# One block of the first chunk gathered by GpSimd in front of its other gathers, instead of picked on TensorE; later places for the last chunk's rows

### What is the reference?

```python
idx = x + OFFSETS                       # 2048 x 24
e = emb[idx]                            # 2048 x 24 x 32
z = e.mean(axis=2)
A = relu(relu(z @ se_w1.T) @ se_w2.T)
v = e * A[:, :, None]
def _bilinear(t):
    p = (einsum('bpe,pef->bpf', t[:, I_IDX, :], bl_W) + bl_b) * t[:, J_IDX, :]
    return p.reshape(t.shape[0], -1)
concat_p = concatenate([_bilinear(e), _bilinear(v)], axis=1)
h = _bn_relu(concat_p @ w1 + b1, g1, be1)   # normalised over all samples
h = _bn_relu(h @ w2 + b2, g2, be2)
return sigmoid((h @ w3 + b3).squeeze(1))
```

### What does the change do?

Chunk 0's block 5 is no longer picked. GpSimd gathers it, in front of the blocks of chunks 1 to 3, after one more small add for its row numbers; TensorE transposes it behind the pick of block 4. The table, parts and one-hot matrices of block 5 go. All later blocks keep their order in GpSimd's list, one place further on, and the buffers and counts are renumbered. For chunk 3 the rows steps move from groups 34 and 50 of chunk 2 to 36 and 53, the hidden layer, gates and first split by two groups. The places for chunks 1 and 2 stay.

```diff
+PICKED = 5
-ROWS_AT = ((8, 20, 44), (8, 24, 46), (12, 34, 50))
-HIDDEN_AT = (48, 50, 54)
+ROWS_AT = ((8, 20, 44), (8, 24, 46), (12, 36, 53))
+HIDDEN_AT = (48, 50, 56)
-GATES_AT = ((53, 54, 55), (55, 56, 57), (58, 59, 60))
-FIRST_SPLIT_AT = (60, 60, 62)
+GATES_AT = ((53, 54, 55), (55, 56, 57), (60, 61, 62))
+FIRST_SPLIT_AT = (60, 60, 64)
...
-            return (((n - 1) * NB + J) // NAT_BLOCKS + 1) * GATHERS
+            return ((n * NB + J - PICKED) // NAT_BLOCKS + 1) * GATHERS
...
-            for J in range(2, NB):
+            for J in range(2, PICKED):
                 load_table(J)
...
-            pool.wait_ge(idx_done, 1)
-
-            for n in range(1, NCH):
-                for J in range(NB):
-                    m = (n - 1) * NB + J - NAT_BLOCKS
+            named = slice(PICKED * FIELDS_PER_BLOCK, F)
+            nc.gpsimd.tensor_tensor(first_names[:], xs[:, 0:TB, named],
+                                    field_base[:, named].unsqueeze(1).to_broadcast([PARTS, TB, FIELDS_PER_BLOCK]),
+                                    ALU.add).then_inc(idx_done, 1)
+            pool.wait_ge(idx_done, 2)
+
+            for n in range(NCH):
+                for J in range(0 if n else PICKED, NB):
+                    m = n * NB + J - PICKED - NAT_BLOCKS
                     if m >= 0:
-                        pool.wait_ge(t_done, m // 2 + 1)
+
+                        pool.wait_ge(t_done, 1 if m == 0 else (m - 1) // 2 + 2)
...
                 pick_rows(2 * k)
-                pick_rows(2 * k + 1)
+                if 2 * k + 1 < PICKED:
+                    pick_rows(2 * k + 1)
+                else:
+                    fill_rows((2 * k + 1,), 0, 0)
```

More of the change, by code:

```diff
@@ L245, in build @@
         field_base = sb("field_base", [PARTS, F], I32)
+        first_names = sb("first_names", [PARTS, TB, FIELDS_PER_BLOCK], I32)
         row_numbers = sb("row_numbers", [PARTS, PICK], I32)
@@ L264, in build @@
         spare_q = Q[:].rearrange("p k s b -> p (k s b)")[0:VP, WP:]
-        tables = [spare_mlp[:, k * TABLE:(k + 1) * TABLE] for k in range(NB)]
-        rests = [spare_mlp[:, (NB + k) * TABLE:(NB + k + 1) * TABLE] for k in range(PART_SLOTS)]
-        lows_at = (NB + PART_SLOTS) * TABLE
+        tables = [spare_mlp[:, k * TABLE:(k + 1) * TABLE] for k in range(PICKED)]
+        rests = [spare_mlp[:, (PICKED + k) * TABLE:(PICKED + k + 1) * TABLE] for k in range(PART_SLOTS)]
+        lows_at = (PICKED + PART_SLOTS) * TABLE
         lows = [spare_mlp[:, lows_at:lows_at + TABLE // 2].bitcast(BF16), spare_ev[:, 0:TABLE // 2].bitcast(BF16)]
@@ L310, in build @@
         x_rows_done, x_turned_ready = sem("x_rows_done"), sem("x_turned_ready")
-        table_in = [sem(f"table_in{J}") for J in range(NB)]
+        table_in = [sem(f"table_in{J}") for J in range(PICKED)]
         rest_done, parts_ready = sem("rest_done"), sem("parts_ready")
@@ L337, in gathered_through @@
         def gathered_through(J, n):
-            return (((n - 1) * NB + J) // NAT_BLOCKS + 1) * GATHERS
+            return ((n * NB + J - PICKED) // NAT_BLOCKS + 1) * GATHERS
         def nat_slot(J, n):
-            return ((n - 1) * NB + J) % NAT_BLOCKS
+            return (n * NB + J - PICKED) % NAT_BLOCKS
         mlp_groups = [range(c * NG // MLP_PIECES, (c + 1) * NG // MLP_PIECES) for c in range(MLP_PIECES)]
@@ L389, in load_mlp_late @@
                 last = (mlp_groups[c].stop * 2 * M1 - 1) // TABLE
-                sp.wait_ge(hot_used, PICK * (last + 1 if last < NB else NB))
+                sp.wait_ge(hot_used, PICK * min(last + 1, PICKED))
                 load_mlp(c)
@@ L482, in _ @@
                                 nat[:, nat_slot(J, n), t, r * E:(r + 1) * E], None, emb,
-                                bass.IndirectOffsetOnAxis(ap=xs[:, n * TB + t, f:f + 1], axis=0)
+                                bass.IndirectOffsetOnAxis(ap=xs[:, n * TB + t, f:f + 1] if n else first_names[:, t, r:r + 1],
+                                                          axis=0)
                             ).then_inc(gathered[nat_slot(J, n)], 16)
@@ L488, in _, with fill_rows @@
         def _(pe):
-            def fill_rows(k, slot, n):
-                for J in (2 * k, 2 * k + 1):
+            def fill_rows(blocks, slot, n):
+                for J in blocks:
                     pe.wait_ge(gathered[nat_slot(J, n)], gathered_through(J, n))
@@ L547, in fill @@
                 elif kind == "rows":
-                    fill_rows(k, slot, n + 1)
+                    fill_rows((2 * k, 2 * k + 1), slot, n + 1)
                 else:
@@ L586, in pick_rows @@
                 for k in range(PICK):
-                    if k % 4 == 0 and J + 1 < NB:
+                    if k % 4 == 0 and J + 1 < PICKED:
                         spread_rows(2 * (J + 1) + k // 4)
@@ L650, in take_rows @@
                 if n == 0:
-                    act.wait_ge(hot_used, 2 * PICK * (k + 1))
-                else:
-                    act.wait_ge(t_done, (n - 1) * NPAIR + k + 1)
+                    act.wait_ge(hot_used, PICK * min(2 * k + 2, PICKED))
+                if n or k == NPAIR - 1:
+                    act.wait_ge(t_done, (n - 1) * NPAIR + k + 2 if n else 1)
                 for J in (2 * k, 2 * k + 1):
@@ L698, in move_halves @@
                                      ).then_inc(halves_moved, 1)
-            for J in range(NB):
+            for J in range(PICKED):
                 if J == 2:
@@ L709, in _ @@
                     take_rows(0, 0, 0)
-                if J == 5:
-                    take_rows(1, 1, 0)
+            take_rows(1, 1, 0)
             take_rows(2, 0, 0)
@@ L779, in _ @@
                     at = J * PICK + k
-                    if k == 4 and J + 1 < NB:
+                    if k == 4 and J + 1 < PICKED:
                         cut_table(J + 1)
```

### Where does the old version spend its time?

The page is one execution under the profiler, slowest core; times in us unless marked ns, Lnnn a source line. Parts: engine busy times, 40 slices in busy tenths (PEclk is TensorE's granted clock), DMA queues, the critical chain, the costliest instruction groups (busy, mean ns, idle before and its releaser), DMA issues.

```text
span 553.6 us, 6900 instructions
## 1 busy us (share of the span) xinstructions
PE 502.6 (91%) x2482; PEld 211.0 (38%) x2482; DVE 448.8 (81%) x418; ACT 74.1 (13%) x83; POOL 285.6 (52%) x296
## 2 busy tenths in 40 slices
PE   3779739999989999999999999999999999999963
PEld 1223224344433334444434344444444444444420
DVE  4799758779869868878799797978888988999851
ACT  3422310010020011010110012010120100000014
POOL 6777777777777777777777777771000000000000
PEclk9989969999999999999999999999999999999996
DMA  6479969935555776184455944555548653647800
GB/s 147 149 161 208 209 188 257 210 88 141 128 136 129 184 174 155 34 200 118 110 149 130 216 118 108 125 125 122 129 104 196 144 132 86 138 98 167 188 10 1
DMA packets 49295, 77.70 MB, mean 140 GB/s; under 512 B 14514, under 2 KB 22122, under 8 KB 48110
## 3 DMA queue, kind: packets, MB, share of 16 engines
q1 hardware_dynamic: 40046, 72.53, 55.3%
q0 software_dynamic: 9216, 4.74, 5.1%
HBM read 14.30 MB, written 0.01 MB: 26 GB/s over the span
## 4 chain that ended last, share of the span: by engine, by line
PE 76%; DVE 9%; DMA 6%; SPq 6%; ACT 2%; issue 1%; DVEq 0%; ACTq 0%
PE sums L539 42%; PE Y L525 26%; SPq L408 4%; DMA mlpW<-in_emb 3%; DVE Q L833 3%; PE Y L593 2%; DVE HL L784 2%; DMA EV<-EV 2%; PE sums L503 1%; PE Y L494 1%; DMA stack<-HL 1%; PE Y L512 1%; SPq L362 1%; DVE mlpW L771 1%; PE Y L630 1%
## 5 line engine op out<-in xcount | busy, mean ns | idle before, releaser
L833 DVE SCALAR_TENSOR_TENSOR Q<-Y,pair_bias,EV 128x1024 f32<-128x1024 f32 x264 | 324.6, 1277 | 63.6 <-PE Y L525 40.8
L481 POOL DMA_INDIRECT nat<-in_emb,xs x288 | 284.1, 986 | 87.8 <-issue 87.2
L539 PE MATMUL sums<-Q,mlpW 128*64 128x512 f32 x1104 | 258.9, 601 | 0.0
L525 PE MATMUL Y<-stack,pairW 128*128 128x512 f32 x624 | 177.8, 417 | 15.3 <-issue 7.1
L525 PEld LDWEIGHTS Y<-stack,pairW 128*128 128x128 f32 x624 | 108.8, 190 | 115.7 <-issue 70.3
L539 PEld LDWEIGHTS sums<-Q,mlpW 128*64 128x64 f32 x1104 | 70.3, 136 | 139.4 <-issue 127.2
L693 ACT CAST HL<-EV 128x1024 fp32r<-128x1024 f32 x24 | 25.1, 1048 | 170.9 <-DMA stack<-HL 156.5
L593 PE MATMUL Y<-HL,mlpW 125*32 125x512 bf16 x480 | 35.9, 424 | 6.6 <-DVE HL L784 6.5
L784 DVE TENSOR_SCALAR HL<-Q,H 125x2048 bf16<-125x2048 f16 x48 | 33.0, 752 | 0.4 <-PE Y L593 0.3
L666 ACT COPY EV<-Y 128x1024 f32<-128x1024 f32 x12 | 12.2, 1016 | 139.8 <-PE Y L494 107.5
L814 DVE TENSOR_TENSOR HL<-EV,HL 128x1024 fp32r<-128x1024 f32 x24 | 29.1, 1214 | 1.1 <-ACT HL L693 1.1
(11 more groups left out here) (54 smaller groups left out, 83.8 us busy)
## 6 DMA issues: line engine op xcount, KB each, us to landing
stack<-HL SPq DMA_DIRECT2D x368, 128.0 KB
mix<-EV SPq DMA_DIRECT2D x24, 256.0 KB
nat<-in_emb,xs POOLq DMA_INDIRECT x288
mlpW<-in_mlp_weights SPq DMA_DIRECT2D x3, 1088.0 KB, 17.0
EV<-EV SPq DMA_DIRECT2D x24, 128.0 KB, 2.8
mlpW<-in_emb SPq DMA_DIRECT2D x6, 500.0 KB
pairW<-Q SPq DMA_DIRECT2D x8, 320.0 KB
pairW<-EV SPq DMA_DIRECT2D x8, 320.0 KB
```

Of the source, the lines that this page charges most:

```text
L481: nc.gpsimd.indirect_dma_start(nat[:, nat_slot(J, n), t, r * E:(r + 1) * E], None, emb, bass.IndirectOffsetOnAxis(ap=xs[:, n * TB + t, f:f ...
L525: mm = nc.tensor.matmul(Y[slot][:, s, :], pairW[:, tile * PARTS:(tile + 1) * PARTS], stack[:, field_at(i, n)[1], s, :], start=(k == 0), st ...
L539: mm = nc.tensor.matmul(acc(n)[s * M1:(s + 1) * M1, :], mlpW[:, g, s, :], Q[:, where, s, :], start=(g == 0), stop=(g == NG - 1))
L833: nc.vector.scalar_tensor_tensor(out=Q[:, at % Q_SLOTS, :, :], in0=Y[slot][:], scalar=pair_bias[:, g:g + 1], in1=second, op0=ALU.add, op1= ...
```

### How long did it take before?

| what | value |
|---|---|
| time, median of 3 | 558.24 us |
| profiled execution, its own time | 555.44 us |
| its span | 553.6 us |
| TensorE busy | 502.6 us, 91% |
| VectorE busy | 448.8 us, 81% |
| GpSimd busy | 285.6 us, 52% |
| transposes L494 | 72 in all, 90.1 to 392.7 us |
| gathers L481 | 288 in all, issued from 5.1 to 375.7 us |

### What was predicted before the run?

Start-up, then a nearly always busy TensorE, were taken to bound the kernel; start-up's 5 us are waited away on GpSimd's longer list, and 558.2 + 4 = 562.2 us. Predicted 562.0 us, range 556.5 to 565.5 us.

### What happened to the run time?

Change in run time: +1.1%.

The kernel after takes 564.26 us (median of 4 runs, 564.17 to 565.02); the kernel before 558.24 us in the same comparison. The ratio is 1.0112, with a 95% interval of 1.0071 to 1.0153: slower, by 6.0 us between the medians.

A forecast was written before the change was run, and what follows sets the result against it.

The forecast's parts named there:

- GpSimd's list shifts by some 21 us: GpSimd's gather list: sixteen more gathers in front put every later block 20.7 us back, the added instruction some 0.4 us.
- Where TensorE stands: Last rows of chunks 1 to 3: TensorE stands some 7 us at the first; the third no longer binds.
- Landing, 3 us: GpSimd's gathers: an estimated 3 us from a gather's issue to its landing.
- The gain of start-up is waited away: Start-up: one block's pick saves about 5.5 us, transposes return about 0.5 us; the 5 us gained are lost waiting.
- The size, 4 us: End of the kernel: moves back by about 4 us, from 558.2 to 562.2 us.
- Which later step binds: Chunk 2's last rows, there at about 276 us: TensorE has to be 4 us later than before at this second place.
- The later places of chunk 3: Chunk 3's last rows: moved by three groups of about 1.7 us, to 397 us; asking only 2 us, no longer binding.

### Why was the prediction right?

The main cause is that the sixteen gathers put in front of GpSimd's list delay all 288 behind it, and that TensorE's fixed list takes the following chunks' rows before they have come. In the trace of the kernel after, TensorE stands 6.85 and 2.75 us for gathered rows, where before it never waited for any. With sixteen unused gathers in front of the list of the kernel before, the pick kept and chunk 3's places moved, the time rose by a ratio of 1.0116 (1.0048 to 1.0185), as by the whole change (1.0112, 558.24 to 564.26 us). With the change made but only four of the sixteen gathers issued, it fell to 553.44 us against 556.70 us.

- *GpSimd's list shifts by some 21 us.* Right. The prediction took 288 gathers, one every 1.291 us, and put sixteen more in front. The last now starts at 398.89 us for 375.74 us, 23.2 us later, of which 1.1 us lies ahead of the first. GpSimd never waits for a buffer; the list is limited by its own issue. The 20.7 us and the 0.4 us for the added instruction were each about 1 us short in this execution.
- *Where TensorE stands.* Half right. The prediction named three places: chunk 0's group 44, chunk 1's group 46 and the last rows. It left out chunk 0's group 20, where the longest wait fell, 6.85 us. Two steps failed here. Only the last rows of each chunk were looked at: by the prediction's own figures (1.291 us a gather, 3 us to land) the 80th gather is there at about 110.5 us, while TensorE, 5 us early, comes to group 20 at about 107.6 us, so it would have stood some 2 us there. And the spacing is not even: the first 80 gathers take (112.26 - 6.27) / 79 = 1.34 us each, the rest (398.89 - 112.26) / 224 = 1.28 us. In the kernel before too the 80th started at 110.24 us, where 1.291 us each gives 107.1 us. The mean over a long list was used at a place early in it, so the rows that were put at 152 us for group 44 came at 155.35 us.
- *Landing, 3 us.* No row stood behind this estimate. In the kernel after it was 2.34, 2.42 and 2.72 us from the start of the gather to the release. Over all runs it was 2.3 to 2.6 us in the seven cases with a DMA share of 0.10 or less between the two, and 2.7 to 4.7 us in the five with 0.72 to 1.00; the 4.7 us fell in the run with the rows of chunks 1 and 2 placed later. The Trainium skill, "DMA: Bandwidth & Descriptors", section "Anatomy of one DMA — SWDGE (gpsimd) path", gives about 2.0 us of fixed cost for a transfer on GpSimd's path, whatever its size. Counted from the start of the gather the releases here all lie above that, and counted from its end, 0.94 us later, those with quiet DMA engines lie below; the trace decides.
- *The gain of start-up is waited away.* Right. The pick that went was put at 5.5 us, less 0.5 us for transposes; TensorE came to group 20 at 107.1 us for 112.6 us, 5.5 us sooner, and found rows that were there only at 114.6 us.
- *The size, 4 us.* Low by a third of the measured 6.0 us. The prediction had TensorE 2 us late behind chunk 0 and 4 us late behind chunk 1's group 46. In the trace the waits add up to 6.85 + 2.75 = 9.6 us against the 5.5 us gained: 4.1 us, which equals the predicted sum by luck, since both waits fell in chunk 0, one of them at a place that was not looked at. And the trace has more: at chunk 1's group 8 TensorE is 6.7 us late (215.5 for 208.8 us), at chunk 2's group 12 7.2 us (340.0 for 332.8 us), and the later places of chunk 3 add about 1 us, which makes the 8.3 us between the two spans. The times are only 6.0 us apart because the profiled execution before was 2.8 us below the median: it shows no stretch at the lower clock between 95 and 530 us, while the kernel before with chunk 3's later places shows one at 167 us. The 2.6 us between 4.1 and 6.7 us were lost between and behind the waits: the delay grew from 1.4 to 2.8 us between groups 20 and 44, and from 5.7 to 6.7 us after group 44. There the granted clock falls, in the kernel after by stretches (us from the start; busy us of PE, PEld, DVE, ACT, POOL with instructions; PEclk; DMA share; GB/s):

```profile
105.00:107.00 2.00, 2.00 (x12) 0.43 (x6) 2.00 (x2) 0.00 (x0) 1.66 (x2) 1.00 0.15 16
107.00:114.60 7.60, 0.75 (x6) 0.42 (x4) 0.26 (x1) 0.00 (x0) 5.66 (x6) 0.74 0.08 13
114.60:117.00 2.40, 2.40 (x8) 2.10 (x9) 0.34 (x1) 1.25 (x2) 1.89 (x2) 0.50 0.08 14
117.00:119.00 2.00, 2.00 (x9) 0.91 (x10) 1.89 (x2) 0.71 (x1) 1.45 (x2) 0.89 0.10 13
119.00:121.00 2.00, 2.00 (x10) 0.63 (x7) 1.47 (x2) 0.00 (x0) 1.70 (x2) 1.00 0.08 11
...
155.30:157.00 1.70, 1.65 (x6) 1.25 (x6) 0.00 (x0) 0.50 (x1) 1.27 (x2) 0.50 0.06 10
157.00:158.50 1.50, 1.50 (x5) 0.53 (x6) 1.09 (x1) 0.51 (x1) 1.20 (x2) 0.53 0.15 20
```

  After 7 us with almost nothing to do TensorE resumes at 0.50, the lower of its two levels (1.2 of 2.4 GHz), the next six pair products take 2.59 us where six took 1.67 us just before the wait, and it is back at full clock by 119 us. The Trainium skill, "TensorE: Matmul & The Clock Gate", Part 1, says that the array is throttled to half rate when idle and released by activity; the rows agree. By these rows TensorE, busy throughout, worked 2.8 us at 0.50 after the first release and 3.1 us after the second. At full clock that work would have taken about half the time, so by this estimate the clock alone accounts for up to 2.9 us, enough for the 2.6 us; no run separates it from the pipeline of TensorE and VectorE filling again.
- *Which later step binds.* The prediction had chunk 1's group 46 as the place that fixes the end. It did not quite come to that: the 6.7 us already lost in chunk 0 had used up its wait, but for some 0.3 us. That it binds all the same as soon as chunk 0 does not was shown by moving only chunk 1's rows later in chunk 0: the waits left chunk 0, TensorE stood 5.36 and 2.77 us at chunk 1's groups 24 and 46, and the time was 564.91 us. With chunk 2's rows moved too, the wait went on to the last rows, 6.86 us, and the time was 563.44 us. In these three settings of the places the time is about the same: what sets it is GpSimd's list.
- *The later places of chunk 3.* The prediction gave them no cost and no gain at the end. Alone they changed the time by nothing that can be seen (ratio 0.9998, 0.9962 to 1.0035), and taken out of the change they left it at 564.60 us. The traces show a cost of about 1 us: the stretch from chunk 2's group 12 to the end takes 220.8 us with the places as before and 221.7 to 221.9 us with the later ones.

### What carries over to other kernels?

An engine at 52% of the span can be at its limit: for the first 376 us GpSimd issued gather after gather without waiting for anything. Its share was low because the 0.30 us between two gathers do not count as busy, and because nothing was left for it after. Before work is put in front of such a list, lay the list's new times beside the fixed places that consume it, each with the rate of its own stretch and not the mean, and count what is gained upstream as lost wherever a consumer then waits. If several places take from the same list, look at each of them: here moving some of them later only handed the wait to the next.

### What was not expected of the hardware?

Two waits of 6.85 and 2.75 us cost more than their length: they were followed by 2.8 and 3.1 us of work at a granted clock of 0.50, and at chunk 1's group 8 TensorE was 2.6 us later than the waits alone explain. The time from the start of a gather to the release of TensorE was 2.3 to 2.6 us where the DMA engines were quiet and up to 4.7 us where they were busy. And the gathers go slower in the first 112 us (1.34 us each) than later (1.28 us). GpSimd's timeline shows nearly all gaps at the same 0.30 us; it is the single gather that takes 1.02 us or, now and then, up to 2.4 us there, instead of 0.94 us; later a long one, up to 1.9 us, is rarer. What lengthens it was not tried.
